# Clipping by ScalarE's max(0, x), a first norm from sums, and a last batch shared by two engines

**Profile.** One profiled execution on the slowest core, in us unless ns is written; L12 is line 12 of the kernel. 1 busy time (PEld: TensorE's weight loads), 2 busy tenths in 40 slices (PEclk: granted clock), 3 DMA queues, 4 the chain that ended last, 5 costly groups with the idle time before them and its releaser, 6 DMA issues.

```text
span 1529.7 us, 30990 instructions
## 1 busy us (share of the span) xinstructions
PE 1424.7 (93%) x11042; PEld 743.8 (49%) x11042; DVE 1322.4 (86%) x2331; ACT 1082.5 (71%) x1777; POOL 1098.7 (72%) x812
## 2 busy tenths in 40 slices
PE   1688999999999999999999999999999999999983
PEld 1215455545555555455555544555555444555442
DVE  2768899999999999999999999999999999998641
ACT  3586677778777777787777777877777777777762
POOL 4124777887777778877777788777777887777674
PEclk9688999999999999999999999999999999999996
DMA  8861434434234344343244443332434443323000
GB/s 211 223 124 37 66 63 77 70 63 69 61 60 77 63 77 76 58 70 63 58 76 63 77 77 61 66 65 61 70 64 77 77 68 59 69 46 47 15 8 14
DMA packets 81112, 108.12 MB, mean 71 GB/s; under 512 B 9664, under 2 KB 59200, under 8 KB 79936
## 3 DMA queue, kind: packets, MB, share of 16 engines
q1 hardware_dynamic: 77744, 93.56, 35.4%
q10 hardware_dynamic: 3216, 12.58, 2.3%
HBM read 38.73 MB, written 8.39 MB: 31 GB/s over the span
## 4 chain that ended last, share of the span: by engine, by line
PE 71%; ACT 12%; DVE 5%; issue 4%; POOL 4%; DMA 2%; SPq 0%; POOLq 0%; ACTq 0%; DVEq 0%
PE s L469 12%; PE ring L525 12%; PE pv L484 12%; PE s L439 11%; PE ring L560 7%; PE ring L536 6%; ACT region L712 4%; PE ring L413 3%; PE ring L493 2%; ACT parts L779 2%; PE ring L547 2%; PE ring L427 2%; ACT y_last L753 1%; ACT y_last L771 1%; DVE maxima L1009 1%
## 5 line engine op out<-in xcount | busy, mean ns | idle before, releaser
L1009 DVE TENSOR_REDUCE maxima<-s 128x1 bf16<-128x512 f32 x1024 | 668.3, 682 | 60.1 <-PE s L439 55.6
L712 ACT ACTIVATE region<-s 128x512 f32<-128x512 f32 x1024 | 576.0, 597 | 133.3 <-PE s L469 123.8
L439 PE MATMUL s<-region 96*128 96x512 bf16 x1024 | 374.3, 391 | 21.7 <-DVE maxima L1009 11.5
L1274 POOL TENSOR_TENSOR region<-region,th 128x512 f32<-128x512 f32 x128 | 161.8, 1273 | 297.1 <-DVE th L1104 295.3
L469 PE MATMUL s<-region 97*128 97x512 bf16 x1024 | 362.2, 384 | 10.0 <-ACT region L712 4.8
L1265 POOL TENSOR_TENSOR region<-region 128x512 f32<-128x512 f32 x192 | 260.3, 1356 | 12.8
L484 PE MATMUL pv<-region,v_ext 128*17 128x512 f32 x2048 | 264.1, 599 | 0.0
L1266 POOL TENSOR_TENSOR region<-region 128x512 f32<-128x512 f32 x192 | 243.9, 1270 | 0.0
L439 PEld LDWEIGHTS s<-region 96*128 96x128 bf16 x1024 | 99.8, 98 | 198.6 <-DVE maxima L1009 74.2
L469 PEld LDWEIGHTS s<-region 97*128 97x128 bf16 x1024 | 93.2, 98 | 187.7 <-ACT region L712 154.1
L1263 POOL TENSOR_TENSOR region<-region 128x1024 f32<-128x1024 f32 x64 | 149.4, 2355 | 0.1
(11 more groups left out here) (104 smaller groups left out, 1812.0 us busy)
## 6 DMA issues: line engine op xcount, KB each, us to landing
region<-parts SPq DMA_DIRECT2D x384, 128.0 KB, 4.8
x_in<-in_x SPq DMA_DIRECT2D x32, 256.0 KB, 2.6
c_in<-in_ctx SPq DMA_DIRECT2D x32, 256.0 KB, 2.9
rope_c<-region SPq DMA_DIRECT2D x64, 128.0 KB, 2.4
x_res<-in_x SPq DMA_DIRECT2D x32, 256.0 KB, 2.6
out<-o_sb SPq DMA_DIRECT2D x32, 256.0 KB, 2.4
region<-in_wg_t ACTq DMA_DIRECT2D x1, 2048.0 KB, 9.2
region<-in_wu_t ACTq DMA_DIRECT2D x1, 2048.0 KB, 7.3
```

Source lines behind the costliest of these rows:

```text
L439: pe.matmul(s1[p][:, :], q_stack[k][0:STACK, h, 128 * c:128 * (c + 1)], k_stack[k][0:STACK, h, :], start=True, stop=True).then_inc(s1_full ...
L712: act.activation(probs[:, n % 8, :], s2[n % 2][:, :], ACT.Exp, scale=SCALE).then_inc(exp_done, 1)
L1009: dve.reduce_max(maxima[:, c, h:h + 1], s1[p][:, :], AXX).then_inc(s1_max[p], 1)
L1274: pool.tensor_tensor(zj, zj, th[:, j % 2, :], ALU.mult).then_inc(glu_done, 1)
```

**Starting point.**

| | before |
|---|---|
| median of three runs | 1534.24 us |
| the profiled execution's own time | 1531.52 us |
| its span in the profile | 1529.7 us |
| TensorE busy (matmul) | 1424.7 us, 93% |
| VectorE busy | 1322.4 us, 86% |
| GpSimd busy | 1098.7 us, 72% |
| ScalarE busy | 1082.5 us, 71% |
| mean granted TensorE clock | 0.974 |
| chain that ended last | PE 71%, ACT 12%, DVE 5%, issue 4%, POOL 4%, DMA 2% |

**Reference program.**

```python
x = x + attention(layernorm(x), ctx)     # q, k, v by 128x128 weights, RoPE on half of a head,
                                         # softmax of 512x512 scores for each head, output weight
h = layernorm(x)
gate, up = bitlinear(h, w_gate), bitlinear(h, w_up)      # 512 -> 2048
y = silu(gate) * up
x = x + bitlinear(fwht(y), w_down)                       # 2048 -> 512, fwht: Walsh-Hadamard over 2048

def bitlinear(x, w):                                     # values of the forward pass
    scale = 128 / clip(max(abs(x), axis=-1), 1e-5)
    xq = clip(round(x * scale), -128, 127) / scale
    s = 1 / clip(mean(abs(w)), 1e-5)
    return xq @ (clip(round(w * s), -1, 1) / s).T
```

**Patch.** The y is rounded as before, but ScalarE then makes max(0, top - y) with top = 12582912 + 127, which is 127 minus the clipped y; the copy out of PSUM behind the transposition turns it round again with scale -1 and bias 127, and VectorE's min is gone. The first norm's statistics are made by ScalarE, from a sum and a sum of squares about the mean, and ScalarE scales x too. In the last batch VectorE makes two of the four gate products and the butterflies of the second half (`tail_half`), and GpSimd the others. The ones for the third factor rows of the score stacks are written over whole stacks by GpSimd, each waited for by the transfers into it. The order of the work is written anew on TensorE, ScalarE, VectorE and the DMA queue, with the turns of the PSUM banks (`RING`); the loop starts at step -6 in place of -3, and the weights' pieces stand at other places.

```diff
-RING = {"up3": 3, "down": 4, "yT1": 4, "wo": 2, ...
+RING = {"yT0": 4, "yT1": 4, "down": 4, "wo": 2, ...
...
-FIRST, LAST = -3, B + 5
+FIRST, LAST = -6, B + 5
...
+        def butterfly(engine, stage, half):
+            src, dst = ((z, z_tmp), (z_tmp, z))[stage % 2]
+            d = 128 << stage
+            lo, hi = (1024 * half, 1024 * (half + 1)) if stage < 3 else (0, INTER)
+            a = src[:, lo:hi].rearrange("p (g two n) -> p g two n", two=2, n=d)
+            o = dst[:, lo:hi].rearrange("p (g two n) -> p g two n", two=2, n=d)
+            if stage == 3:
+                return engine.tensor_tensor(o[:, :, half, :], a[:, :, 0, :], a[:, :, 1, :],
+                                          ALU.subtract if half else ALU.add)
+            engine.tensor_tensor(o[:, :, 0, :], a[:, :, 0, :], a[:, :, 1, :], ALU.add)
+            return engine.tensor_tensor(o[:, :, 1, :], a[:, :, 0, :], a[:, :, 1, :], ALU.subtract)
...
             def hadamard(b, j):
...
-                pe.wait_ge(had16_done, 2 * b + 1 + j // 2)
+                if b == B - 1 and j > 1:
+                    pe.wait_ge(tail_done, 1)
+                else:
+                    pe.wait_ge(had16_done, 2 * b + 1 + j // 2)
...
-            def whole_y(b, j):
+            def below_top(b, j):
...
-                act.activation(yq[:, 1024 * j:1024 * (j + 1)], ys[:, 1024 * j:1024 * (j + 1)], ACT.Copy, bias=-ROUND) \
-                   .then_inc(whole, 1)
+                act.activation(yq[:, 1024 * j:1024 * (j + 1)], ys[:, 1024 * j:1024 * (j + 1)], ACT.Relu, scale=-1.0,
+                               bias=top[:, :]).then_inc(yq_done, 1)
...
             def yT_out(b, j):
...
-                                              bank(f"yT{j}")[:, :].bitcast(BF16), ACT.Copy))
+                                              bank(f"yT{j}")[:, :].bitcast(BF16), ACT.Copy, scale=-1.0, bias=127.0))
...
+            def norm1_stats(b):
...
+                link(act.activation(xn[:, :], x_in[:, k, :], ACT.Identity, accum_out=st1[:, 0:1]))
+                link(act.activation(st1[:, 1:2], st1[:, 0:1], ACT.Copy, scale=-1.0 / T))
+                link(act.activation(xn[:, :], x_in[:, k, :], ACT.Square, bias=st1[:, 1:2], accum_out=st1[:, 2:3]))
+                act.activation(ve1[:, :], st1[:, 2:3], ACT.Copy, scale=1.0 / T, bias=LN_EPS).then_inc(var1_done, 1)
+            def norm1_apply(b):
...
+                act.activation(st1[:, 3:4], st1[:, 1:2], ACT.Copy, scale=rs1[:, 0:1]).then_inc(shift_done, 1)
+                act.wait_ge(shift_done, b + 1)
+                act.activation(xn[:, :], x_in[:, b % 2, :], ACT.Identity, scale=rs1[:, 0:1], bias=st1[:, 3:4]) \
+                   .then_inc(xn_done, 1)
...
-            def norm1_stats(b):
...
-                norm1_chain.link(dve, dve.bn_stats(st1[:, :], x_in[:, k, :]), before_special=True)
-                norm1_chain.link(dve, dve.bn_aggr(mv1[:, :], st1[:, :]))
-                dve.tensor_scalar(ve1[:, :], mv1[:, 1:2], LN_EPS, None, ALU.add).then_inc(var1_done, 1)
-            def norm1_apply(b):
...
-                dve.tensor_scalar(xn[:, :], x_in[:, b % 2, :], mv1[:, 0:1], rs1[:, 0:1],
-                                  ALU.subtract, ALU.mult).then_inc(xn_done, 1)
...
+            def tail_half(b):
+                if b != B - 1:
+                    return
+                for j in (2, 3):
+                    moved(dve, f"gate{j}", b)
+                    moved(dve, f"up{j}", b)
+                    zj = z[:, 512 * j:512 * (j + 1)]
+                    dve.tensor_tensor(zj, zj, th[:, j % 2, :], ALU.mult).then_inc(tail_steps, 1)
+                dve.wait_ge(tail_steps, 2)
+                dve.wait_ge(had16_done, 2 * b)
+                for stage in range(3):
+                    butterfly(dve, stage, 1).then_inc(tail_steps, 1)
+                    dve.wait_ge(tail_steps, 3 + stage)
+                dve.wait_ge(had8_steps, 6 * b + 3)
+                butterfly(dve, 3, 1).then_inc(tail_done, 1)
...
-            def clip_y(b, j):
...
-                dve.tensor_scalar(half, half, 127.0, None, ALU.min).then_inc(yq_done, 1)
...
-            for k in range(2):
-                pool.memset(k_stack[k][STACK:STACK + 1, :, :], 1.0).then_inc(ones_rows_set, 1)
-                pool.wait_ge(ones_rows_set, k + 1)
...
+            def ones_rows(b, k):
+                if b == 0:
+                    unstaged(pool, k)
+                    pool.memset(k_stack[k][:, :, :], 1.0).then_inc(ones_rows_set, 1)
...
             def hadamard_last(b, half):
-                if live(b):
-                    butterfly(3, half).then_inc(had16_done, 1)
+                if not live(b) or b == B - 1 and half:
+                    return
+                if b == B - 1:
+                    pool.wait_ge(tail_steps, 5)
+                butterfly(pool, 3, half).then_inc(had16_done, 1)
...
             def step(t):
+                ones_rows(t + 6, 0)
+                ones_rows(t + 6, 1)
                 rstd1(t + 1)
+                ones_rows(t - 1, 2)
```

More of the change, by code:

```diff
@@ L307, in stack_part @@
                     sp.nop(nofuse=True)
-                    if b == 2:
-                        sp.wait_ge(third_ones_set, 1)
+                    if b < 3:
+                        sp.wait_ge(ones_rows_set, b + 1)
                         sp.nop(nofuse=True)
@@ L585, in step @@
                 scores(t - 2, 25)
+                score_max(t - 1, 21)
+                score_max(t - 1, 22)
+                weigh(t - 2, 5)
                 score_max(t - 1, 23)
-                weigh(t - 2, 5)
                 scores(t - 2, 26)
@@ L640, in step @@
[L640 to L643, removed]
+                project(t + 1, "q")
+                score_max(t, 6)
+                scores(t - 1, 8)
+                score_max(t, 7)
+                project(t + 1, "k")
+                gate_up(t - 2, "gate", 2)
                 scores(t - 1, 9)
                 scores(t - 1, 10)
+                score_max(t, 8)
                 score_max(t, 9)
                 weigh(t - 1, 1)
+                scores(t - 1, 11)
@@ L658, in step @@
+                weigh(t - 1, 2)
                 score_max(t, 13)
-                y_transpose(t - 3, 0)
                 score_max(t, 14)
-                scores(t - 1, 15)
-                weigh(t - 1, 2)
+                scores(t - 1, 17)
+                gate_up(t - 2, "up", 3)
+                gate_sum(t + 1)
                 score_max(t, 15)
-                gate_sum(t + 1)
+                scores(t - 1, 18)
             for t in range(FIRST, LAST):
@@ L771, in yT_out @@
                 free(f"yT{j}", act.activation(yqT[:, 8 * j:8 * (j + 1), :].rearrange("p c n -> p (c n)"),
-                                              bank(f"yT{j}")[:, :].bitcast(BF16), ACT.Copy))
+                                              bank(f"yT{j}")[:, :].bitcast(BF16), ACT.Copy, scale=-1.0, bias=127.0))
+            def norm1_stats(b):
+                if not live(b):
+                    return
+                k = b % 2
+                link = lambda ins: norm1_chain.link(act, ins)
+                norm1_chain.start(b)
+                full(act, "q", b - 1)
+                wait(act, rstd1_done, b)
+                act.wait_ge(loaded[k], 16 * (b - k) + 32)
+                link(act.activation(xn[:, :], x_in[:, k, :], ACT.Identity, accum_out=st1[:, 0:1]))
[3 more added lines that the diff above has]
+            def norm1_apply(b):
+                if not live(b):
+                    return
+                full(act, "q", b - 1)
+                act.wait_ge(rstd1_done, b + 1)
+                act.activation(st1[:, 3:4], st1[:, 1:2], ACT.Copy, scale=rs1[:, 0:1]).then_inc(shift_done, 1)
+                act.wait_ge(shift_done, b + 1)
+                act.activation(xn[:, :], x_in[:, b % 2, :], ACT.Identity, scale=rs1[:, 0:1], bias=st1[:, 3:4]) \
+                   .then_inc(xn_done, 1)
             def first_part(b):
@@ L850, in step @@
[L850 to L874, removed]
+                norm1_apply(t + 1)
+                exps(t - 1, 2)
+                sign_piece(t - 2, 2, 4)
@@ L875, in step @@
+                exps(t - 1, 3)
+                tanh(t - 2, 0)
+                exps(t - 1, 4)
+                tanh(t - 2, 1)
+                exps(t - 1, 5)
+                load_weights(t, 1, 1)
+                abs_piece(t + 1, 0, 0)
                 round_y(t - 3, 0)
                 sign_piece(t - 2, 2, 5)
+                abs_piece(t - 1, 2, 1)
+                load_weights(t + 3, 0, 0)
                 exps(t - 1, 6)
-                whole_y(t - 3, 0)
-                sign_piece(t - 2, 2, 6)
+                exps(t - 1, 7)
@@ L890, in step @@
-                abs_piece(t - 1, 2, 3)
+                abs_piece(t + 1, 0, 1)
                 exps(t - 1, 12)
                 exps(t - 1, 13)
+                sign_piece(t, 0, 1)
+                exps(t - 1, 14)
                 sign_piece(t, 0, 2)
-                exps(t - 1, 14)
-                yT_out(t - 3, 0)
```

(144 more changed lines are left out.)

192 lines of the change are left out of this document (51 added, 141 removed).

**Predicted.** It took TensorE, nearly full and stalled by VectorE's load, as the bound: 1534 - 32 (steady state) - 10.5 (last batch) - 0.5 (last clip) = 1491, given as 1494 us because the steady gain was least certain; range 1472 to 1518.

**After the run.** The edit saved 1.5% of the run time.

The kernel after the change takes 1510.26 us (median of four runs, 1509.19 to 1511.61) where the kernel before took 1533.52 us on the same chip. The ratio is 0.9852, with a 95% interval of 0.9836 to 0.9867: 23 us faster. The profiled execution has a span of 1508.0 us, against 1529.7 before.

A forecast was written before the change was run, and what follows sets the result against it.

The forecast's parts named there:

- the cause that was named: Steady state: VectorE, doing something else between two reductions, stalls TensorE; moving clip and first norm off it gives about 32 us.
- the moved orders: Order of work on the engines: said to serve the same balance, given nothing of their own.
- The steady state: About 3.8 us of each batch leaves VectorE; 1.1 us of each of some 29 batches comes back, about 32 us.
- Its own counter-case: Steady state: ScalarE's added norm steps and new order delay exponentials by 1.7 us a batch, giving 1577 us; slower 0.07.
- The last batch: End of the kernel: with the second half on VectorE, GpSimd's own half sets the end at 1494.5, 10.5 us saved.
- The clip of the last chain: Last chain at the end: one clip fewer, worth half a microsecond.
- The start: Ahead of the first norm: left as it was, the two memsets still standing ahead of it on GpSimd.

**Why the prediction was right about the time and wrong about its cause.**

The direction and the range held: 1494 us was forecast, 1472 to 1518, and 1510.26 came. Of the 40 us expected, 23 were there. That the time fell into the range was in part luck: the cause that was named gives about a third of the steady gain, and the moved orders, which were put at nothing, give the rest. A batch is timed below from one residual add of VectorE to the next, in one profiled execution; "the new order" is all of the change's reordering, PSUM bank turns and longer start included.

**The steady state: the reason fell, the size was too large.** The prediction said that VectorE's load makes TensorE stall, that 1.1 us of the 3.8 us a batch taken off would come back, and that the moved orders are worth nothing of their own. It is nearly the other way round. Moving the clip alone off VectorE, in the old order, took 1.86 us of a 44 us stretch off VectorE; the batch went from 43.54 to 43.48 us, and the kernel's median from 1534.45 to 1530.35 us. Moving the norm too, in the old order, made the kernel 24 us slower, 19.4 of them ahead of the first residual add, with a batch of 43.79 us. The new order with both steps still on VectorE took 43.13 us, and the whole change 42.90. **The main cause of the measured gain is the new order of the work: 0.41 us for each of 31 batches, 12.6 us of the 19.6 of the steady state; the load taken off VectorE in that order adds 0.23 us a batch, 7.0 us.** The end gave 6.7 us more, and the start took 4.6. In the old order the loads of TensorE's score weights waited 106.5 us (of 1040) for ScalarE's exponentials and 30.4 us for VectorE's reductions; with the clip gone the second fell by 8.8 us and the first grew by 7.2, so VectorE had little to give back. The new order made it 92.7 and 87.8, and the relief then brought the second down to 58.3. As the two waits together grew while the batch got shorter, they don't say what the new order saves; which engine's order does it, or the bank turns, was not tried. The relief itself was 3.2 us a batch and not 3.8: with the last batch on GpSimd VectorE's busy time was 1220.3 us in place of 1322.4.

The step that failed is the one from "VectorE is busy 41.08 of 44 us" to "so TensorE waits for it". A high busy share is no wait; the waits of the trace before stood 3 to 1 for ScalarE, and the prediction doesn't use them. Its own counter-case (ScalarE's added steps delay the exponentials that TensorE waits for, 1.7 us a batch) has its direction from the old order, where moving both steps made a batch 0.25 us longer and the wait for ScalarE 125.5 us in place of 106.5; in the new order the same move left that wait at 94.1 us against 92.7.

**Why there was not more to gain.** The prediction treated TensorE as the only other bound. With half of the down matmuls left out, 1.73 us of TensorE's time, a batch fell by just 0.30 us, to 42.60. By the chain of that run a loop through GpSimd's products and butterflies, the attention's mixing and turning back, the output weight and the next gate products sets it there, and TensorE waited 1.2 us a batch for the attention (30.8 us, 25 times), which it doesn't in the changed kernel. If that loop is the bound, the changed kernel is within 0.30 us a batch of it; the loop was not itself varied.

**The last batch: mechanism right, term too large.** 10.5 us were expected, on the sum that GpSimd's half takes its usual 1.29 us an operation and VectorE's about 0.7. Putting the last batch back on GpSimd cost 6 us. From the last residual add to the Hadamard matmuls it is 29.74 us in place of 34.65, 4.9 us less, and the matmuls take 5.30 us in place of 6.44, at the higher granted clock (0.71 in place of 0.58). What was left out is that the two engines slow one another: VectorE's operations took 1.64 to 1.76 us while GpSimd worked and 0.69 us when it rested, GpSimd's 1.59 to 1.71 in place of 1.27, GpSimd then waited 3.37 us for VectorE's half, and its last stage took 3.29 us in place of the 2.38 expected. Some 1.2 us on the butterflies, 3.4 of waiting and 0.9 on the last stage are nearly all of the 5.6 us by which the start of the Hadamard matmuls missed the 10.5. All butterflies on VectorE, with GpSimd idle, took the same time as the shared batch (1509.56 us).

**The clip of the last chain** was put at half a microsecond. From ScalarE's first copy of the last Hadamard to the end of the span it is 17.4 us in place of 18.2 (1508.0 - 1490.57 and 1529.7 - 1511.53), so about right.

**The start** was put at no change, and cost 4.6 us until the first residual add. It is the same with the first norm back on VectorE in the new order (4.8 us), so the norm is not to blame but something else in the order of the first batches. When the second batch's score matmuls begin, 0.5 us of it is there (80.24 us in place of 79.70); the rest comes between that and the residual add. What costs it was not tried.

**What to carry to other kernels.**

Before work is moved off an engine that is 93% busy, read who waits for it: here the waits named another engine, and taking 4% of a stretch off it shortened a batch by 0.06 us in the order as it was. A hand-written order and the balance of load are one thing: over 31 batches the same two steps moved were 7.9 us of loss in the old order, at the places chosen there, and 7.0 us of gain in the new. Where two engines are to share a stage, price their operations from a stretch in which both run: here sharing the butterflies was no faster than leaving them all to the faster engine.

**What the hardware showed that was not expected.**

The clip on VectorE was much longer at times than at others, and GpSimd was slower for it. Its 64 instances before the change took from 0.404 to 1.976 us (minimum, median and maximum in ns):

```profile
L1128 DVE TENSOR_SCALAR y_last<-y_last x64: 404/692/1976, 189.4 to 1521.4; 128x1024 bf16<-128x1024 bf16 x64
```

GpSimd's butterflies took 1356 ns in the mean before (the longest 1807), and 1271 ns with the clip alone gone (the longest 1285):

```profile
L1265 POOL TENSOR_TENSOR region<-region 128x512 f32<-128x512 f32 x192 | 260.3, 1356 | 12.8
```

```profile
L1260 POOL TENSOR_TENSOR region<-region 128x512 f32<-128x512 f32 x192 | 244.0, 1271 | 12.8
```

VectorE's reductions and products that read PSUM (0.68 us each) ran beside GpSimd all the time without such a spread: before the change from 0.628 to 0.696 us and from 0.675 to 0.693. The half microsecond that GpSimd so gained in each batch (16.3 us over 32 batches) came with a batch only 0.06 us shorter; in the chain that ended last GpSimd had 4% before.
